# Row normalization moved to ScalarE with eight buffers, and router logits computed with the turned tile as stationary operand

## What was changed

ScalarE normalizes each tile as `Identity(rstd * x + shift)`, where VectorE now computes `shift = -mean * rstd` beside `rstd`. There are XNB = 8 `xn` buffers, the last three of which lie in `xT_hi`; the waits on the stores are adapted. In ScalarE's order the next group is normalized ahead of the evictions of the present one. VectorE's two power scans come after all groups. Each tile's logits come from four matmuls with the turned tile (128 x 128) as stationary operand and the gate (8 columns) as moving one, straight into the 128 x 8 layout, two tiles behind the turns; the `logitsT` copy and the turn back are gone.

```diff
-        xn = [place(f"xn{q}", [P, D], F32, xg_at + 4 * D * q) for q in range(G)]
+        xn = [place(f"xn{q}", [P, D], F32, xg_at + 4 * D * q) for q in range(XNB)]
...
@@ -398,10 +394,10 @@
                     sp.dma_start(bias_row[:, :], bias.rearrange("(a d) -> a d", a=1).to_broadcast([P, D]))\
                         .then_inc(bias_loaded, 16)
 
-            with sp.Fori(0, NG) as i:
-                for q in range(G):
-                    sp.wait_ge(xn_ready, i * G + q + 1)
-                    sp.dma_start(xn_tiles[ds(i * G + q, 1)].rearrange("a p d -> (a p) d"),
+            with sp.Fori(0, NT // XNB) as i:
+                for q in range(XNB):
+                    sp.wait_ge(xn_ready, i * XNB + q + 1)
+                    sp.dma_start(xn_tiles[ds(i * XNB + q, 1)].rearrange("a p d -> (a p) d"),
...
@@ -564,20 +560,28 @@
                                bias=eps[:, 0:1]).then_inc(sd_ready, 1)
 
 
+            def normalize(n):
+
+                root(n)
+                act.wait_ge(rstd_ready, n + 1)
+                for t in range(n * G, (n + 1) * G):
+                    if t >= XNB:
+                        act.wait_ge(xnT_full, t - XNB + 1)
+                        act.wait_ge(xn_stored[t % XNB], 16 * (t // XNB))
+                    act.activation(xn[t % XNB][:, :], xs[:, t, :], ACT.Identity, bias=shift[:, t:t + 1],
+                                   scale=rstd[:, t:t + 1]).then_inc(xn_ready, 1)
+
             act.activation(scrap[:, 7:8], eps[:, 0:1], ACT.Sqrt)
-            root(0)
+            normalize(0)
             for n in range(NG):
+                if n + 1 < NG:
+                    normalize(n + 1)
+                else:
+
+                    act.wait_ge(base_ready, 1)
+                    act.activation(scrap[:, 6:7], scrap[:, 5:6], ACT.Exp)
                 for t in range(n * G, (n + 1) * G):
                     turned_out(t)
-                if n + 1 < NG:
-                    root(n + 1)
-                else:
-
-                    act.wait_ge(base_ready, 1)
-                    act.activation(scrap[:, 6:7], scrap[:, 5:6], ACT.Exp)
-                act.wait_ge(logitsT_full, n + 1)
-                act.activation(logitsT[0:E, n * G * P:(n + 1) * G * P], logitsT_ps[n % 2][0:E, :], ACT.Copy)\
-                    .then_inc(logitsT_ready, 1)
             act.wait_ge(shifted_ready, 1)
             act.activation(R[1][:, :, :], R[0][:, :, :], ACT.Exp).then_inc(exp_ready, 1)
 
...
@@ -719,26 +721,17 @@
                 chain(dve.scalar_tensor_tensor(nt1[:, part], mv[:, part, 1], EPS, rs[:, part], ALU.add, ALU.mult))
                 chain(dve.scalar_tensor_tensor(nt1[:, part], nt1[:, part], -0.5, rs[:, part], ALU.mult, ALU.mult))
                 chain(dve.scalar_tensor_tensor(rstd[:, part], nt1[:, part], 1.5, rs[:, part], ALU.add, ALU.mult))
-                for q in range(G):
-                    t = n * G + q
-                    if n:
-
-                        dve.wait_ge(xnT_full, t - G + 1)
-                        dve.wait_ge(xn_stored[q], n * 16 + XN_CREDIT)
-                    dve.tensor_scalar(xn[q][:, :], xs[:, t, :], mv[:, t, 0:1], rstd[:, t:t + 1],
-                                      ALU.subtract, ALU.mult).then_inc(xn_ready, 1)
-
-            variances(0)
-
+                dve.scalar_tensor_tensor(shift[:, part], mv[:, part, 0], -1.0, rstd[:, part], ALU.mult, ALU.mult)\
+                    .then_inc(rstd_ready, 1)
+
+            for n in range(NG):
+                variances(n)
+                normalize(n)
             dve.wait_ge(consts_ready, 12)
             for k in range(2):
                 last = dve.tensor_tensor_scan(power[k][:, :], bc(dv[:, k:k + 1], [P, D]), diagonal[:, :], 0.0,
                                               ALU.mult, ALU.add)
             powers = step_of(last)
-            normalize(0)
-            for n in range(1, NG):
-                variances(n)
-                normalize(n)
             dve.wait_ge(dve_step, powers)
             dve.wait_ge(w1_loaded, 16)
 
...
@@ -761,7 +754,7 @@
             def by_e(v):
                 return bc(v[:, :].unsqueeze(1), te)
 
-            dve.wait_ge(logits_full, NG)
+            dve.wait_ge(logits_full, NT)
             lg = logits.rearrange("p (t e) -> p t e", e=E)
             chain(dve.tensor_reduce(V[0][:, :], lg, AX_X, ALU.max))
...
@@ -857,6 +850,8 @@
             chain(dve.tensor_copy(tile_f[:, :, :], tile_i[:, :, :]))
 
 
+            for q in range(TPS, XNB):
+                dve.wait_ge(xn_stored[q], 16 * (NT // XNB))
             for k in range(TOP_K):
...
@@ -952,28 +947,22 @@
                 if t >= 3:
 
                     pe.wait_ge(xnT_ready, t - 2)
-                turn(up_bank(t), xn[t % G], xnT_full, 1)
-
-            def turn_logits(n):
-
-                pe.wait_ge(logitsT_ready, n + 1)
-                for t in range(n * G, (n + 1) * G):
-                    last = pe.transpose(logits[:, t * E:(t + 1) * E], logitsT[0:E, t * P:(t + 1) * P],
-                                        ident[0:E, 0:E])
+                turn(up_bank(t), xn[t % XNB], xnT_full, 1)
+
+            def token_logits(t):
+
+                pe.wait_ge(xnT_ready, t + 1)
+                for k in range(DC):
+                    last = pe.matmul(logits[:, t * E:(t + 1) * E], xnT[:, t, k, :], gate[:, k, :],
+                                     start=(k == 0), stop=(k == DC - 1))
                 last.then_inc(logits_full, 1)
 
-            for n in range(NG):
-                for t in range(n * G, (n + 1) * G):
-                    turn_xn(t)
-                if n >= 1:
-                    turn_logits(n - 1)
-
-                pe.wait_ge(xnT_ready, (n + 1) * G)
-                for k in range(DC):
-                    last = pe.matmul(logitsT_ps[n % 2][0:E, :].rearrange("e (q t) -> e q t", q=G), gate[:, k, :],
-                                     xnT[:, n * G:(n + 1) * G, k, :], start=(k == 0), stop=(k == DC - 1))
-                last.then_inc(logitsT_full, 1)
-            turn_logits(NG - 1)
+            for t in range(NT):
+                turn_xn(t)
+                if t >= 2:
+                    token_logits(t - 2)
+            for t in range(NT - 2, NT):
+                token_logits(t)
             pe.wait_ge(decay_ready, DC)
 
             def decay_product(t):
```

More of the change, by code:

```diff
@@ L75, in decay_moe_kernel @@
     NKT = TOP_K * NT
+    XNB = 2 * G
     PICK = 8
@@ L92, in decay_moe_kernel @@
     DECAY_CREDIT = 2
-    XN_CREDIT = 16
     BASE_CREDIT = 4
@@ L168, in decay_moe_kernel @@
         pick_tile = place("pick_tile", [P, NKT, 2, NTAB], F32, xT_at)
-        logitsT = place("logitsT", [P, T], F32, xT_at)
-        assert T <= TPS * 2 * D
-        xn = [place(f"xn{q}", [P, D], F32, xg_at + 4 * D * q) for q in range(G)]
-        assert G <= TPS and NKT * 2 * NTAB <= TPS * 2 * D
+        xn = [place(f"xn{q}", [P, D], F32, xg_at + 4 * D * q) for q in range(XNB)]
+        assert xT_at == xg_at + 4 * D * TPS and XNB <= 3 * TPS and NKT * 2 * NTAB <= TPS * 2 * D
         xnT = place("xnT", [P, NT, DC, P], F32, w13_at[2])
@@ L203, in decay_moe_kernel @@
         rstd = place("rstd", [P, NT], F32)
+        shift = place("shift", [P, NT], F32)
         R = [place(f"route{n}", [P, NT, E], F32) for n in range(8)]
@@ L229, in decay_moe_kernel @@
         decay_ps = [up_ps[2], out_ps[TPS - 1]]
-        logitsT_ps = [out_ps[1], out_ps[2]]
         logits = out_ps[0][:, 0:NT * E]
@@ L250, in decay_moe_kernel @@
         sd_ready = sem("sd_ready")
+        rstd_ready = sem("rstd_ready")
         xn_ready = sem("xn_ready")
-        xn_stored = [sem(f"xn_stored{q}") for q in range(G)]
+        xn_stored = [sem(f"xn_stored{q}") for q in range(XNB)]
         xnT_full = sem("xnT_full")
         xnT_ready = sem("xnT_ready")
-        logitsT_full = sem("logitsT_full")
-        logitsT_ready = sem("logitsT_ready")
         logits_full = sem("logits_full")
@@ L513, in _ @@
             pool.wait_ge(ids_ready, 1)
-            for q in range(G):
-                pool.wait_ge(xn_stored[q], 16 * NG + XN_CREDIT)
+            for q in range(XNB):
+                pool.wait_ge(xn_stored[q], 16 * (NT // XNB))
             gather(0)
@@ L564, in root @@
                                bias=eps[:, 0:1]).then_inc(sd_ready, 1)
+            def normalize(n):
[7 more added lines that the diff above has]
+                                   scale=rstd[:, t:t + 1]).then_inc(xn_ready, 1)
             act.activation(scrap[:, 7:8], eps[:, 0:1], ACT.Sqrt)
-            root(0)
+            normalize(0)
             for n in range(NG):
-                for t in range(n * G, (n + 1) * G):
-                    turned_out(t)
                 if n + 1 < NG:
-                    root(n + 1)
+                    normalize(n + 1)
                 else:
@@ L577, in _ @@
                     act.activation(scrap[:, 6:7], scrap[:, 5:6], ACT.Exp)
-                act.wait_ge(logitsT_full, n + 1)
```

(29 more changed lines are left out.)

## The program it belongs to

```python
xn = _layernorm(x, axis=-1)
out = jnp.einsum('bes,st->bet', xn, Wr + Wc) + bias       # decay part
router_logits = x_flat @ gate_w                            # x_flat: xn as 2048 x 512, gate_w: 512 x 8
router_probs = jax.nn.softmax(router_logits, axis=-1)
topk_w, topk_idx = jax.lax.top_k(router_probs, TOP_K)      # TOP_K = 2
topk_w = topk_w / jnp.sum(topk_w, axis=-1, keepdims=True)
# rows sorted by expert, M = 1792
h = silu(ragged_dot(x_rep_sort, w1, group_sizes)) * ragged_dot(x_rep_sort, w3, group_sizes)
out_sort = ragged_dot(h, w2, group_sizes)
x = x + decay_part + moe_part
```

## The kernel as it stood

| | before |
|---|---|
| time, median of 3 runs | 1134.46 us (1131.02 to 1134.63) |
| the profiled execution: time, span | 1133.04 us, 1131.5 us |
| busy, share of the span: PE / DVE / ACT / POOL | 96% / 38% / 35% / 27% |
| last group's `xn` (L728) on VectorE | 35.23 to 39.05 us |
| first routing step on the logits (L766) | 45.28 us |
| prefix matmul of the routing (L995) | 54.20 us |
| first up matmuls of the expert loop (L1039) | 108.57 us |
| TensorE's granted clock, 24:32, 32:40, 40:48 us | 1.00, 0.79, 1.00 |

### One profiled run, no edit

The page is one execution under the profiler, slowest core; times in us unless marked ns, Lnnn a source line. Parts: engine busy times, 40 slices in busy tenths (PEclk is TensorE's granted clock), DMA queues, the critical chain, the costliest instruction groups (busy, mean ns, idle before and its releaser), DMA issues.

```text
span 1131.5 us, 16757 instructions
## 1 busy us (share of the span) xinstructions
PE 1087.4 (96%) x6032; PEld 929.9 (82%) x6033; DVE 426.9 (38%) x671; ACT 400.0 (35%) x638; POOL 310.2 (27%) x214
## 2 busy tenths in 40 slices
PE   4888999999999999899999999999999999999995
PEld 2456998988888888799998998989898888888884
DVE  7994433323333333242323433334323333243232
ACT  2422433343334333342324333343323433253233
POOL 5555221033113311213013311033101331134113
PEclk9988999999999999999999999999999999999998
DMA  7262623354117412632315423354033543344313
GB/s 261 75 209 76 194 101 112 112 102 160 56 58 192 136 43 101 178 83 103 112 49 140 101 82 111 111 102 158 0 111 111 103 158 112 100 104 158 110 56 43
DMA packets 93074, 126.78 MB, mean 112 GB/s; under 512 B 5792, under 2 KB 65184, under 8 KB 93024
## 3 DMA queue, kind: packets, MB, share of 16 engines
q1 hardware_dynamic: 82992, 100.17, 26.9%
q0 software_dynamic: 10032, 25.96, 10.5%
HBM read 107.76 MB, written 18.35 MB: 111 GB/s over the span
## 4 chain that ended last, share of the span: by engine, by line
PE 92%; DVE 3%; issue 3%; POOL 1%; DMA 1%; ACT 1%; POOLq 0%; SPq 0%; ACTq 0%; DVEq 0%
PE up_ps L1039 57%; PE out_ps L1058 30%; PE up_ps L943 2%; PE out_ps L983 1%; DVE xn L728 1%; PE out_ps L973 1%; PE up_ps L983 1%; DVE stats L706 1%; DMA xs<-in_L_attn_x_dram 0%; POOL x_rows L504 0%; DMA x_rows<-xn_rows,gather_ids 0%; ACT xnT L558 0%; POOL out_dram L542 0%; POOLq L299 0%; DVE route L778 0%
## 5 line engine op out<-in xcount | busy, mean ns | idle before, releaser
L1039 PE MATMUL up_ps<-xT_hi,w_hi 128*128 128x272 f32 (+1 forms) x1344 | 433.4, 322 | 3.0 <-issue 3.0
L1039 PE MATMUL up_ps<-xT_lo,w_hi 128*128 128x272 f32 (+1 forms) x1344 | 433.4, 322 | 0.0
L1039 PE MATMUL up_ps<-xT_hi,w_lo 128*128 128x272 f32 (+1 forms) x1344 | 433.3, 322 | 0.0
L493 POOL TENSOR_TENSOR w_lo<-w_raw,w_hi 128x1024 fp32r<-128x1024 f32 x57 | 151.9, 2665 | 680.8 <-ACT w_hi L613 680.7
L920 DVE TENSOR_TENSOR g<-up_ps,silu 128x272 f32<-128x272 f32 (+1 forms) x168 | 88.1, 524 | 512.6 <-PE up_ps L1039 512.6
L1039 PEld LDWEIGHTS up_ps<-xT_hi,w_hi 128*128 128x128 f32 x1344 | 253.2, 188 | 21.8 <-issue 3.4
L1039 PEld LDWEIGHTS up_ps<-xT_lo,w_hi 128*128 128x128 f32 x1344 | 253.2, 188 | 18.2
L1039 PEld LDWEIGHTS up_ps<-xT_hi,w_lo 128*128 128x128 f32 x1344 | 253.1, 188 | 17.5
L654 ACT ACTIVATE gT_hi<-g 128x272 fp32r<-128x272 f32 (+1 forms) x168 | 83.7, 498 | 339.8 <-DVE g L920 339.8
L1058 PE MATMUL out_ps<-w_hi,gT_hi 128*128 128x512 f32 (+1 forms) x504 | 198.0, 393 | 0.0
L1058 PE MATMUL out_ps<-w_hi,gT_lo 128*128 128x512 f32 (+1 forms) x504 | 196.8, 391 | 0.0
(11 more groups left out here) (135 smaller groups left out, 417.7 us busy)
## 6 DMA issues: line engine op xcount, KB each, us to landing
w_raw<-in_L_ffn_w_dram SPq DMA_DIRECT2D x174, 512.0 KB, 5.5
xs<-in_L_attn_x_dram SPq DMA_DIRECT2D x8, 512.0 KB, 8.2
xn_rows<-xn SPq DMA_DIRECT2D x16, 256.0 KB, 2.2
out_dram<-xs POOLq DMA_DIRECT2D x4, 1024.0 KB, 5.3
x_rows<-xn_rows,gather_ids POOLq DMA_INDIRECT x45, 5.6
out_dram<-x_rows,scatter_ids POOLq DMA_INDIRECT x36, 5.5
w_row<-in_L_attn_weight_dram SPq DMA_DIRECT2D x1, 256.0 KB, 5.7
xn_rows<-zeros POOLq DMA_DIRECT2D x1, 256.0 KB, 5.7
```

What stands on the lines that cost most here:

```text
L493: pool.tensor_tensor(w2_lo[W2_BUF[c]][:, :], raw[RAW_BUF[c]][:, W13:W13 + W2E], w2_hi[W2_BUF[c]][:, :].bitcast(F32), ALU.subtract).then_in ...
L1039: last = pe.matmul(bank[:, 0:n], lhs[:, block], rhs[:, k, first:first + n], start=(i == 0), stop=(i == 3 * DC - 1))
```

## A guess before measuring

VectorE was taken to bound the router stretch before, TensorE its end after: tile 8 evicted near 31.5 us plus 9.8 us gives logits at about 41.3 against 45.2, 4 us earlier, so 1130.2 us, from 1126.5 to 1134.5.

## On the chip

Change in run time: +1.2%.

The changed kernel took 1146.43 us (median of 4 runs, 1145.14 to 1149.79) against 1133.04 us (4 runs) before: the ratio is 1.0124, 95% interval 1.0108 to 1.0141. It is slower by about 13 us, where 4 us less was forecast.

What follows compares the result with a forecast made beforehand.

Steps and rivals of the forecast that it cites:

- taking 0.11 us for one ... the logits of a tile cost 0.9 us: Router logits on TensorE: eight half-matmuls with a 128x128 load each, 0.11 us apiece, 0.9 us a tile.
- four turns at 0.52 us: Router stretch on TensorE: the four transpositions of a tile were taken to cost 0.52 us, from 2.06 for 16.
- eight tiles of logits and five turns: End of the router stretch: work left on TensorE once tile 8 is evicted near 31.5 us, 9.8 us, logits at about 41.3.
- last normalization at about 31 us: Head of the router stretch: ACT (ScalarE), at about 5.1 us a group plus an idle microsecond, finishes normalizing at about 31 us.
- a group's root stands behind evictions: ScalarE's order in the router stretch: the root waits behind evictions, exposing VectorE's steps as an idle microsecond of ACT.
- VectorE as the bound before: First 46 us of the old kernel: VectorE bounds, last group's rows ready at 39.1 us, then a 6.2 us tail.
- the path behind the logits: Routing, gather and expert loop after the logits: they only start earlier or later with the logits, passing the 4 us on whole.
- The way to the other side: Router logits: load-bound matmuls at the lower clock take twice as long, 7 us or more added, kernel 1137.8 us; slower given 0.10.

## Looking back

### Why the prediction was wrong

The prediction was 1130.2 us, faster by 4 us; measured were 1146.43 us, slower by 13 us.

**The main cause.** TensorE ran the router stretch at its 1.2 GHz level from its first transposition until the logits were done, and it became the engine that bounds. With the per-tile logits put alone into the kernel before, the kernel took 1145.21 us (ratio 1.0097, interval 1.0080 to 1.0114), and there the granted clock stood at 0.50 from 20 us to the end of the logits. In the changed kernel the four turns of a tile take 0.95 us and its logits 1.51 us, the same as at that granted 0.50. With dummy matmuls of 512 columns added, the clock read 0.99 to 1.00 from 24 us on and the same instructions took 0.44 and 0.79 us. So the low level doubles a tile. With 16 tiles in a row and TensorE never idle, VectorE's first routing step on the logits comes at 57.0 us instead of 45.3.

**The failed step: "taking 0.11 us for one ... the logits of a tile cost 0.9 us", and four turns at 0.52 us.** Both rates were read in the old kernel at 37 to 45 us, right beside gate matmuls with 512 columns, at the 2.4 GHz level. At that level they hold (0.79 and 0.44 us measured). The change itself removes those gate matmuls and sets 128x128 loads with 8 columns in their place, and with them the level is not reached. The tail of "eight tiles of logits and five turns", reckoned at 9.8 us, took 19.2 us, from the eviction of tile 8, which ended at 37.8 us, to 57.0; it also held a sixth turn and the end of tile 7's logits.

**The head of the stretch: "last normalization at about 31 us".** It ended at 37.3 us (34.37 + 2.93). The order of ScalarE was described rightly (a group's root stands behind evictions), but the evictions themselves wait for turned tiles, and in the changed kernel these come at the pace of the slow turns and logits. Part of the miss is there at the higher level too. With four float32 dummy matmuls ahead of the logits and two light bfloat16 ones in each tile, the level held up to 37 us, and a group still took 7.3 us where about 6.1 was reckoned: 1.07 us of it ScalarE waits for the group's fourth turned tile, a wait that the sum leaves out. The last normalization ended at 34.0 us there, and tile 8's logits began at 34.49. From there eight tiles of logits at 0.79 us and six turns at 0.44 would end at 43.5 us at the earliest. By this estimate the change would have won at most 1.8 us, and not 4, with the clock held.

**ScalarE's order.** With ScalarE's normalization kept and the old logits put back the kernel took 1140.17 us (ratio 1.0055, interval 1.0038 to 1.0072), with the first routing step at 49.8 us. The 4.5 us against before come from the head: the second group is normalized ahead of the first evictions, so the first logits' matmuls start at 21.8 us instead of 17.0 and run mostly at the lower level (5.54 us instead of 3.60). Behind them a group takes 7.1 us, less than before. With the evictions put first in the changed kernel, 1144.80 us were measured: a few microseconds at most hang on that order.

**VectorE as the bound before, and the path behind the logits.** Both right in the main. In the chain of waits before, VectorE bounds until 31.3 us. From there the chain runs through the gate matmuls at the lower level (5.09 us) and ScalarE's evictions, which end at 40.5 us, about when VectorE's last rows (39.05 us) would have been turned and evicted anyway. The delay of 11.75 us at the first routing step is 12.1 us in the expert loop.

**The way to the other side.** It was named correctly, "the load-bound logits matmuls run at the lower clock level", but sized at "7 us or more": it counted only the doubled logits of the last eight tiles, and neither the turns nor the whole queue of tiles that builds up from 20 us on. And slower was given 1 chance in 10, though the trace of before already showed the low level twice, in turns of 421 ns up to 14.9 us and in the gate matmuls of 32.7 us, which took 5.09 us and not 3.60. Both rates should have been worked out at the lower level as well, and the sum made with each.

The Trainium skill, "TensorE: Matmul & The Clock Gate", section "What's actually happening", has the lower level as the default that activity lifts. For the first matmuls of the kernel the trace agrees (421 ns for the first transpositions, before and after). Yet from 20 to 57 us TensorE was busy without a gap in the changed kernel, and the level stayed low.

**What stays open.** No run held TensorE at 2.4 GHz through the whole stretch without paying 0.96 us a tile for it, so the kernel's time with the level alone restored was not measured. The kernels with dummy matmuls took 1142 to 1147 us with runs up to 17 us apart. Part of the difference between their traces is idle time of TensorE at a change of superblock near 485 us and the lower level that goes with it: 4.75 us of idle time in one, 0.11 in another, 3.02 before. What decides it was not found.

### What to carry to other kernels

Read the duration of a TensorE instruction together with the clock level it ran at, and ask whether the new instruction stream will be granted that level: replacing long moving operands by many full weight loads with a few columns lost the level here, and everything else in the stretch (the turns) doubled with it. Moving work to an engine that also evicts for the bounding engine puts both in one queue; price the queue, not the sum of busy times: here the first evictions stood behind four more normalizations, and TensorE was idle for 6.3 us.

### What the runs showed of the hardware

- TensorE can be busy without a gap (20.00 of 20.00 us, from 20 to 40 us) and stay at 1.2 GHz all the while, when its work is 128x128 float32 loads with 8 columns and transpositions of 128: a transposition took 421 ns throughout, and the first decay product behind the logits still took 4.35 us, the second 2.16.
- Transpositions alone had brought the higher level in the kernel before: the first twelve, TensorE's first work, took 421 ns each, and the next four, from 15.7 us on, 273 ns.
- More work made it faster: with 0.96 us of dummy matmuls of 512 columns in each tile a tile took 2.19 us instead of 2.46.
- A granted clock of 1.00 in the profile can mean that no change has been recorded yet. The Trainium skill, "TensorE: Matmul & The Clock Gate", section "Seeing it yourself", warns that the recorded clock events can be unreliable; here the transposition of 421 ns under a printed 1.00, against 273 ns, is such a case.
- With two bfloat16 dummy matmuls a tile (0.45 us) one kernel kept the higher level until 37 us and another until 28.6 us, and then lost it. The runs of the first spread over 17 us, where those of the kernel before beside it lie within 3 us.
- At a change of superblock near 480 to 490 us, far behind the changed stretch, TensorE was idle for 0.11, 3.02 or 4.75 us in three kernels that have the same code there, and the granted clock over the 20 us from 480 us was 1.00, 0.93 and 0.83 on average.
